# Local attention: the last chunk of queries as one item of all four head groups

### Which function is being tuned?

```python
DIM, NUM_HEADS, HEAD_DIM, WINDOW = 128, 16, 8, 32
EXT = WINDOW // 2
...
qkv = (x @ w_qkv.T + b_qkv).reshape(b, n, 3, h, hd).transpose(2, 0, 3, 1, 4)
...
dots = jnp.einsum('bhgqd,bhgkd->bhgqk', qw, kw) * SCALE
dots = jnp.where(valid[None, None, :, None, :], dots, -jnp.inf)
attn = jax.nn.softmax(dots, axis=-1)
out = jnp.einsum('bhgqk,bhgkd->bhgqd', attn, vw)
out = out.transpose(0, 2, 1, 3).reshape(b, n, c)
return out @ w_proj.T + b_proj          # added to x
```

### What does the change do?

The last chunk is one item of all four groups in place of four items, so there are 17 items. Its eight tiles (four groups of the 96-query tile, then four of the 32-query tile) stand side by side in buffers of 512 columns. Its rows come from eight `pick` events, two for each group, all in the step before its own. Tiles of equal width and key count are one instruction on DVE and ACT. The tile buffers are sized for eight tiles, among them `mt`, which POOL clears in the normalization ahead of the stage. `project` of the fourth chunk comes in the step of the merged item's `o`, ahead of it.

```diff
+        TPM = NG * (NLT - (NLC - 1) * TPI)
...
-        qs = sb("qs", [P, AHEAD, QI], F16)
+        qs = sb("qs", [P, AHEAD, CH], F16)
...
-        top16 = sb("top16", [P, 2, TPI, GH])
-        mt = sb("mt", [P, 2, TPI, GH, Q4], F16)
-        prob = sb("prob", [P, 4, 2, QI])
-        o = sb("o", [P, 3, QI])
-        rden = sb("rden", [P, TPI, GH])
+        top16 = sb("top16", [P, 2, TPM, GH])
+        mt = sb("mt", [P, 2, TPM, GH, Q4], F16)
+        prob = sb("prob", [P, 4, 2, CH])
+        o = sb("o", [P, 3, CH])
+        rden = sb("rden", [P, TPM, GH])
...
-        ITEMS = [(c, n) for c in range(NLC) for n in range(NG)]
+        ITEMS = [(c, (n,)) for c in range(NLC - 1) for n in range(NG)] + [(NLC - 1, tuple(range(NG)))]
         NI = len(ITEMS)
+        LAST_OF = [max(i for i in range(NI) if ITEMS[i][0] == c) for c in range(NLC)]
...
-        def runs(c):
-            us = list(tiles(c))
-            whole = [u for u in us if queries(u) == QT]
-            return [(0, len(whole), QT, P)] + [(u - us[0], u - us[0] + 1, queries(u), keys(u)) for u in us[len(whole):]]
+        def placed(i):
+            c, ns = ITEMS[i]
+            out, at = [], 0
+            for t in tiles(c):
+                for n in ns:
+                    out.append((len(out), n, t, at, queries(t), keys(t)))
+                    at += queries(t)
+            return out
+
+        def runs(i):
+            out = []
+            for y, n, t, at, w, kn in placed(i):
+                if out and out[-1][2:4] == (w, kn):
+                    out[-1] = (out[-1][0], y + 1, w, kn, out[-1][4], at + w)
+                else:
+                    out.append((y, y + 1, w, kn, at, at + w))
+            return out
...
-            c, n = ITEMS[i]
-            if n == NG - 1:
-                put("back", c)
+            if i == LAST_OF[ITEMS[i][0]]:
+                put("back", ITEMS[i][0])
...
-                put("pick", s + 1, 0)
-                put("pick", s + 1, 1)
+                for y in range(len(ITEMS[s + 1][1])):
+                    put("pick", s + 1, 0, y)
+                    put("pick", s + 1, 1, y)
...
+                c, n = ITEMS[s - 3][0], ITEMS[s - 3][1][0]
+                if c == NLC - 1:
+                    put("project", c - 1)
                 close(s - 3)
-                c, n = ITEMS[s - 3]
-                if n == 0 and c:
+                if n == 0 and 0 < c < NLC - 1:
                     put("project", c - 1)
...
                     if j == 0:
-                        pe.wait_ge(read, AT["pick", i, 1] + 1)
-                    for y, t in enumerate(tiles(c)):
-                        for w in range(queries(t) // WIN):
+                        pe.wait_ge(read, AT["pick", i, 1, len(ITEMS[i][1]) - 1] + 1)
+                    for y, n, t, _, many, _ in placed(i):
+                        for w in range(many // WIN):
...
-                    nc.vector.tensor_tensor(qs[:, i % AHEAD, 0:e_ - b], rows[:, n, 0, b:e_], bank.bitcast(F16)[:, 0:e_ - b],
-                                            ALU.add).then_inc(read, 1)
+                    for a_, e_, w, _, at, end in runs(i):
+                        b = placed(i)[a_][2] * QT
+                        last = nc.vector.tensor_tensor(
+                            qs[:, i % AHEAD, at:end].rearrange("p (n x) -> p n x", n=many),
+                            rows[:, ns[0]:ns[0] + many, 0, b:b + (end - at) // many],
+                            bank.bitcast(F16)[:, at:end].rearrange("p (n x) -> p n x", n=many), ALU.add)
+                    last.then_inc(read, 1)
...
-                    for a_, e_, w, _ in runs(c):
-                        last = nc.vector.tensor_tensor(heads[0:w, c % 2, a_:e_, n, :, :], o_rows[0:w, a_:e_, :, 0:HD],
+                    for a_, e_, w, _, _, _ in runs(i):
+                        to = heads[0:w, c % 2, a_:e_, ns[0], :, :] if len(ns) == 1 else heads[0:w, c % 2, a_ // NG, :, :, :]
+                        last = nc.vector.tensor_tensor(to, o_rows[0:w, a_:e_, :, 0:HD],
...
-            for a_, e_, w, kn in runs(c):
-                cols = slice(a_ * QT, (e_ - 1) * QT + w)
+            for a_, e_, w, kn, at, end in runs(i):
+                cols = slice(at, end)
                 last = nc.scalar.activation(prob[0:kn, S % 4, :, cols], psS[S % 2][0:kn, :, cols], ACT.Exp, scale=SC)
...
+            for y, n, t, at, w, kn in placed(i):
```

More of the change, by code:

```diff
@@ L324, in span, with width @@
             return (a, e) if kind == 0 else (a + 2 * EXT if c else 0, e + 2 * EXT)
-        def runs(c):
-            us = list(tiles(c))
-            whole = [u for u in us if queries(u) == QT]
-            return [(0, len(whole), QT, P)] + [(u - us[0], u - us[0] + 1, queries(u), keys(u)) for u in us[len(whole):]]
+        def placed(i):
[14 more added lines that the diff above has]
+            return out
+        def width(i):
+            return runs(i)[-1][5]
         VS = [range(a, min(a + TPC, NLT)) for a in range(0, NLT, TPC)]
@@ L355, in local_attention @@
                 put("v", y)
-        put("pick", 0, 0)
-        put("pick", 0, 1)
+        put("pick", 0, 0, 0)
+        put("pick", 0, 1, 0)
         FRONT = len(EVENTS)
@@ L376, in local_attention @@
             if s < NI:
-                c, n = ITEMS[s]
+                c, n = ITEMS[s][0], ITEMS[s][1][0]
                 if c + 1 < NLC and n < 2:
@@ L418, in events_pe @@
                 elif what == "pick":
-                    _, i, kind = EVENTS[u]
-                    c, n = ITEMS[i]
+                    _, i, kind, y = EVENTS[u]
+                    c, n = ITEMS[i][0], ITEMS[i][1][y]
                     b, e_ = span(c, kind)
@@ L447, in events_pe @@
                     pe.wait_ge(mt_ready, i + 1)
-                    for y, t in enumerate(tiles(c)):
-                        w = queries(t)
-                        last = nc.tensor.transpose(bank.bitcast(F16)[:, y * QT:y * QT + w],
+                    for y, n, t, at, w, _ in placed(i):
+                        last = nc.tensor.transpose(bank.bitcast(F16)[:, at:at + w],
                                                    mt[0:w, i % 2, y, :, :].rearrange("p j r -> p (j r)"), M.identH[0:w, 0:w])
@@ L454, in events_pe @@
                     i = EVENTS[u][1]
-                    c, n = ITEMS[i]
                     pe.wait_ge(o_out, i + 1)
-                    for y, t in enumerate(tiles(c)):
-                        w = queries(t)
-                        last = nc.tensor.matmul(bank[0:w, y * GH * RD:(y + 1) * GH * RD], o[:, i % 3, y * QT:y * QT + w],
+                    for y, n, t, at, w, _ in placed(i):
+                        last = nc.tensor.matmul(bank[0:w, y * GH * RD:(y + 1) * GH * RD], o[:, i % 3, at:at + w],
                                                 sel[:, :], start=True, stop=True)
@@ L463, in events_pe @@
                     c = EVENTS[u][1]
-                    pe.wait_ge(read, AT["o", c * NG + NG - 1] + 1)
+                    pe.wait_ge(read, AT["o", LAST_OF[c]] + 1)
                     for y, t in enumerate(tiles(c)):
@@ L524, in events_dve @@
                     i = EVENTS[u][1]
-                    c, n = ITEMS[i]
-                    b, e_ = span(c, 0)
+                    c, ns = ITEMS[i]
+                    many = len(ns)
                     if i >= AHEAD:
                         dve.wait_ge(scores, 2 * (i - AHEAD) + 2)
-                    nc.vector.tensor_tensor(qs[:, i % AHEAD, 0:e_ - b], rows[:, n, 0, b:e_], bank.bitcast(F16)[:, 0:e_ - b],
-                                            ALU.add).then_inc(read, 1)
+                    for a_, e_, w, _, at, end in runs(i):
[5 more added lines that the diff above has]
+                    last.then_inc(read, 1)
                 elif what == "o":
                     i = EVENTS[u][1]
-                    c, n = ITEMS[i]
-                    o_rows = bank[:, 0:TPI * GH * RD].rearrange("p (t j r) -> p t j r", t=TPI, r=RD)
+                    c, ns = ITEMS[i]
+                    o_rows = bank[:, 0:TPM * GH * RD].rearrange("p (t j r) -> p t j r", t=TPM, r=RD)
                     if i:
                         dve.wait_ge(read, AT["o", i - 1] + 1)
-                    for a_, e_, w, _ in runs(c):
+                    for a_, e_, w, _, _, _ in runs(i):
                         last = nc.vector.reciprocal(rden[0:w, a_:e_, :], o_rows[0:w, a_:e_, :, HD])
@@ L577, in score @@
                 pe.wait_ge(probs, S - 1)
-            for y, t in enumerate(tiles(c)):
-                w, kn = queries(t), keys(t)
+            for y, n, t, at, w, kn in placed(i):
                 for jj in range(2):
                     part = slice((2 * jp + jj) * Q4, (2 * jp + jj + 1) * Q4)
-                    last = nc.tensor.matmul(psS[S % 2][0:kn, jj, y * QT:y * QT + w], rows[part, n, 1, t * QT:t * QT + kn],
-                                            qs[part, i % AHEAD, y * QT:y * QT + w], start=True, stop=True)
+                    last = nc.tensor.matmul(psS[S % 2][0:kn, jj, at:at + w], rows[part, n, 1, t * QT:t * QT + kn],
```

(14 more changed lines are left out.)

### Where does the old version spend its time?

One profiled execution on the slowest core, in us unless ns is written; L12 is line 12 of the kernel. 1 busy time (PEld: TensorE's weight loads), 2 busy tenths in 40 slices (PEclk: granted clock), 3 DMA queues, 4 the chain that ended last, 5 costly groups with the idle time before them and its releaser, 6 DMA issues. The chain is left out here.

```text
span 2065.5 us, 33104 instructions
## 1 busy us (share of the span) xinstructions
PE 1827.9 (88%) x12722; PEld 731.9 (35%) x12722; DVE 1637.8 (79%) x2652; ACT 1186.5 (57%) x1621; POOL 348.8 (17%) x210
## 2 busy tenths in 40 slices
PE   5995555899999999999999999996988999996998
PEld 2663442333333333333333333223322222333665
DVE  6666976898888888888888888786798999874666
ACT  2331216776676676767767677552466677774222
POOL 3000003321322213222133131001500000001110
PEclk9996677999999999999999999998799999998999
DMA  1000000000000000000000000002000000000001
GB/s 54 3 2 12 0 18 25 1 1 1 1 1 1 1 1 1 1 1 1 1 1 1 1 1 1 1 1 70 1 1 1 1 1 2 1 2 2 16 24 29
DMA packets 11149, 14.68 MB, mean 7 GB/s; under 512 B 2160, under 2 KB 9072, under 8 KB 10480
## 3 DMA queue, kind: packets, MB, share of 16 engines
q1 hardware_dynamic: 10992, 12.56, 1.9%
HBM read 11.50 MB, written 1.05 MB: 6 GB/s over the span
## 5 line engine op out<-in xcount | busy, mean ns | idle before, releaser
L1242 DVE TENSOR_TENSOR ca_acc<-ca_acc,ca_prob 128x1024 f32<-128x1024 f32 x480 | 651.3, 1357 | 84.5 <-ACT ca_prob L1195 54.7
L1195 ACT ACTIVATE ca_prob<-ps,ca_shift 128x1024 f32<-128x1024 f32 x512 | 542.0, 1110 | 152.1 <-PE ps L1136 152.1
L1146 PE MATMUL ps<-ca_prob,ca_v 128*64 128x512 f32 x2048 | 496.3, 605 | 0.0
L1784 ACT ACTIVATE gq_prob<-ps 128x1024 f32<-128x1024 f32 (+3 forms) x320 | 273.2, 896 | 116.4 <-PE ps L1755 63.9
L1128 PE MATMUL ps<-ca_qhh,ca_kT 128*128 128x512 f16 x1024 | 270.7, 383 | 20.4 <-ACT ca_prob L1195 15.2
L1688 DVE TENSOR_REDUCE gq_part<-ps 128x1 f32<-128x512 f32 x384 | 240.9, 683 | 24.5 <-PE ps L1631 23.5
L1146 PEld LDWEIGHTS ps<-ca_prob,ca_v 128*64 128x64 f32 x2048 | 124.5, 136 | 256.5 <-issue 255.4
L1631 PE MATMUL ps<-gq_k,gq_qall 64*128 64x512 f16 (+3 forms) x640 | 192.1, 365 | 25.4 <-DVE gq_part L1688 14.4
L1082 POOL TENSOR_TENSOR ca_rnorm<-ca_norm,ca_minus_half 128x16 f32<-128x16 f32 x32 | 115.2, 3601 | 521.5 <-DVE ca_norm L1054 521.5
L1136 PE MATMUL ps<-ca_qlo,ca_kT 64*128 64x512 f16 x1024 | 156.3, 384 | 0.0
L1775 PE MATMUL ps<-gq_prob,gq_v 128*32 128x512 f32 (+3 forms) x1280 | 154.2, 555 | 0.5 <-ACT gq_o L1790 0.5
(11 more groups left out here) (274 smaller groups left out, 2329.8 us busy)
## 6 DMA issues: line engine op xcount, KB each, us to landing
ex_wgu<-in_mx_wgu SPq DMA_DIRECT2D x8, 256.0 KB, 2.7
ca_w<-in_ca_w SPq DMA_DIRECT2D x1, 1536.0 KB, 6.0
la_masks<-in_la_masks SPq DMA_DIRECT2D x1, 1040.0 KB, 5.2
x<-in_x SPq DMA_DIRECT2D x4, 256.0 KB, 3.6
gq_cos<-in_gq_cos SPq DMA_DIRECT2D x1, 1024.0 KB, 5.8
gq_sin<-in_gq_sin SPq DMA_DIRECT2D x1, 1024.0 KB, 7.0
ex_wd<-in_mx_wd SPq DMA_DIRECT2D x8, 128.0 KB, 2.7
out<-x SPq DMA_DIRECT2D x4, 256.0 KB, 2.5
```

The lines of the kernel that those rows point to most:

```text
L1146: last = nc.tensor.matmul(psO[c % 2][j * DH:(j + 1) * DH, :], v[n % 2][:, kt, j * DH:(j + 1) * DH], prob[:, G % HELD, j, :], start=(kt == ...
L1195: nc.scalar.activation(prob[:, G % HELD, :, :], psS[G % 2], ACT.Exp, bias=shift[:, 0:1], scale=1.0 / (K_UP * Q_UP)).then_inc(probs, 1)
L1242: nc.vector.tensor_tensor(a, a, prob[:, G % HELD, :, :], ALU.add).then_inc(added, 1)
L1784: nc.scalar.activation(prob[:, S % HELD, :, a:CH], psS[S % 2][:, :, a:CH], ACT.Exp, scale=SC).then_inc(probs, 1)
```

### How fast was the old version?

| what | before |
|---|---|
| median of 3 runs | 2074.27 us (2072.07 to 2074.87) |
| the profiled execution's own time | 2067.28 us |
| its span in the trace | 2065.5 us |
| PE busy | 1827.9 us (88%) |
| DVE busy | 1637.8 us (79%) |
| ACT busy | 1186.5 us (57%) |
| first instruction of local attention's own block | 26.86 us |
| first instruction of the next stage | 187.40 us |
| mean granted TensorE clock of the whole run | 0.943 |

### What did the forecast say?

No engine was taken as full; a chain of PE, DVE and ACT round trips bound the stage's end. 10.8 us gained, less 1.7 and 0.7 us, made net 8.4 us: 2066 us, 8 times in 10 between 2062 and 2071 us.

### Did it help?

The edit hardly moved the run time (-0.48%).

The changed kernel took 2063.27 us (median of 20 executions, 2060.29 to 2080.22), the kernel before 2073.91 us (20 executions, 2070.18 to 2083.23). The ratio is 0.9952 with a 95% interval of 0.9936 to 0.9969, so the change saves 0.3 to 0.6%, 10.6 us by the medians. In a later comparison on one chip it was 2060.61 us against 2076.15 us, ratio 0.9934 (0.9909 to 0.9960).

What follows compares the result with a forecast made beforehand.

Steps and rivals of the forecast that it cites:

- The new steps: End of local attention, first short item's maxima to last addition: 22.7 us in place of 33.5 us, so 10.8 us gained.
- The merged item's maxima: Merged item's own step, with as many maxima matmuls as a full item but no picks: about 5.2 us.
- its values and the turning back: Merged item's values and the turning back of chunk four: 5.5 us, from the 6.72 us step without its maxima.
- the projections and the drain: Projection, `o`, turning back and last projection one after another: 7.5 us of the 10.64 us drain.
- its turn and scores beside the values of the item before, 4.5 us: Merged item's turn and scores, beside the previous item's values: 4.5 us, the 5.2 us estimate's step without maxima.
- the 5.14 us step: Step of the kernel before, begun at 153.59 us, whose length the forecast used for the merged item's maxima.
- Six more picks in the step ahead: Six more picks in the step of 7.80 us, at DVE's pace of 0.28 us each: 1.7 us given back.
- The stretch of 7.80 us: Step of the kernel before in which the forecast placed the six more picks, 1.7 us.
- The larger clearing on POOL: Ahead of the stage, the cleared `mt` grows from 1280 to 2048 columns: 0.7 us more, paid in full.
- Everything later moves forward with unchanged length: Behind local attention, all later work was to start earlier by the net 8.4 us and keep its length.
- The feared way to a slower end: Picks pay whole round trips, 5.1 us, then PE at half clock: about 2079 us; chance of slower by over 0.2%: 0.03.
- The rival that the gain is the clock alone: Last steps of local attention: denser PE work keeps the granted clock up, giving the gain; posed with the experiments, no chance given.

### Why the prediction came out as it did

The main cause of the gain is the three pipeline steps that the change removes at the end of local attention. From the query sums of the last full item (DVE's `la_qs` of item 15) to the next stage, the kernel took 33.0 us before and 22.0 us after (21.6 us in a second profile), and that stretch lies wholly on the path, because the next stage begins only when it ends. With the other three groups of the last chunk left out, so that the steps are gone and nothing is widened, the stretch was 18.3 us; with two items of two groups in place of one of four it was 27.8 and 31.3 us, the first of them at a granted clock of 0.68, below the 0.71 before. So the time falls with the number of items, although each of the items left is wider, and with two items at 0.68 it did so without more clock.

- **The new steps: 22.7 us in place of 33.5 us, from the first short item's maxima to the last addition.** Measured: 23.4 us. The sum came out well because errors in it cancelled; one of its four terms was wrong. The merged item's maxima were put at 5.2 us (5.55 measured), its values and the turning back at 5.5 us (4.99), the projections and the drain at 7.5 us (6.47). The term that failed is "its turn and scores beside the values of the item before, 4.5 us": it took 6.41 us, and 6.29 us in a second profile. It had been read as the 5.14 us step, which ran at 0.93, less its maxima. In the merged item's step the clock fell behind the first scores: from them to the second scores, with the values of the item before between them, it took 3.14 us at a granted clock of 0.60, where the 5.14 us step took 1.98 us at 1.00. Leaving out the maxima saved almost nothing: to the first scores the step took 1.29 us against 1.46 us with maxima, as PE stood idle for 0.76 us until DVE had the query sums. With one group alone in the last item, that is narrower, the same step ran at the full clock and took 4.02 us; what of the 6.41 us is the clock and what the width was not isolated. The two terms behind it were too high by 0.5 and 1.0 us and made up for most of the 1.9 us.
- **Six more picks in the step ahead, 1.7 us.** Counted from the first pick's matmul to PE's next maxima, two picks took 0.71 us before (145.08 to 145.79 us) and eight took 2.05 us after (149.28 to 151.33 us), both at a granted clock of 1.00. So six more cost 1.34 us, 0.4 us less than forecast. The stretch of 7.80 us by which the forecast named their step begins only behind the two picks; nothing in the sum hung on that.
  Behind the picks the trace has what the forecast had not: from there to the last chunk's first maxima the same work took 7.80 us before, at a clock of 0.61, and 6.50 us after, at 0.74. That 1.30 us pays the picks back. It was 6.47 us in a second profile of the change and 6.80 to 8.96 us in six profiles with two or four picks; whether the eight picks bring the higher clock is not shown.
- **The larger clearing on POOL, 0.7 us.** Right: with the buffers alone changed, the block began 0.64 us later, counted from the normalization's start (19.81 against 19.17 us). In the profile of the change only 0.23 us of it can be seen (19.40 us), since PE's transposes there took 3.78 us in place of 4.20 us; in a second profile of it 0.57 us.
  The Trainium skill, SBUF — State Buffer, section "Who interferes with whom", says that a VectorE operation in a mode with two ports and a GpSimd operation hold a shared pair of ports one at a time, and names `tensor_scalar` among those that can. By that rule DVE's small operation waits until POOL's clearing ends, and the trace agrees: with the larger clearing a `tensor_scalar` of 16 columns stood for 7.70 us, until 18.93 us, and POOL's clearing of `la_v`, begun at 9.42 us, ended at 18.91 us.
- **Everything later moves forward with unchanged length.** Right within the spread: 1878.05 us before and 1877.13 us after, from the end of the stage to the end of the span, and 1875.1 to 1878.4 us over eight profiles.
- **The total.** 8.4 us were forecast, 10.6 us by medians were measured, with an interval of 6.4 to 13.3 us (0.0031 and 0.0064 of 2073.91 us). With its terms as measured the sum would be 8.1 us: 10.1 from the steps (33.53 less 23.42), less 1.3 for the picks and 0.6 for the clearing. The 1.3 us of clock behind the picks, which was not forecast, brings it to 9.4 us. That 8.4 us came so near is in part luck, as the errors of the terms cancelled; the rest of the difference is inside the spread of the executions.
- **The feared way to a slower end**, each pick paying a whole round trip and PE at the half clock behind it, did not come: the eight picks overlapped on PE and DVE (2.05 us in all). PE did fall to a granted clock of 0.55 for 3.8 us right behind them, but the merged item's maxima ran at 1.00 again.

The rival that the gain is the clock alone is out. With unused matmuls in the waits of the kernel before, the clock over that last stretch was 0.80, as after the change (0.79), and the stretch was still 34.5 us. By estimate the added matmuls took 6.7 us of it (half of the 13.49 us of 36 such matmuls); without all of that 27.7 us are left, 5.7 us more than after the change. And two items of two groups shortened the stretch by 5.2 us at a lower clock than before. A share of the gain may still be the clock: with 20 items the stretch was 33.0 us at 0.71 and, with the change's larger buffers, 35.5 us at 0.63, so a difference of 0.08, as between before and after, may be worth some 2.5 us of the 11, and by the run with the unused matmuls some 5.3 us at most. That share was not isolated.

What the merging saves besides steps is the number of instructions: eight pairs of exponentials at 0.43 us, 3.4 us, became two pairs at 1.07 us, 2.1 us. The Trainium skill, Perfetto Trace Analysis, section "Optimizing Scalar/DVE Operations", says that these engines pay an overhead for each instruction, and that larger operations can improve throughput if the engine is saturated. The trace agrees on the overhead, with that 1.3 us of ACT time, though ACT was not saturated here (busy for 7.43 of the 33.01 us before). How much of it lay on the path was not measured.

### What carries over to other kernels?

At the end of a software pipeline, small remainder items cost far more than their share of the work: here an item with about a quarter of the columns went through maxima and scores in a step of 4.9 us at the full clock (its values and transposing out were still a full item's), and a full item's step took some 6.5 us (the exponentials of two full items in a row began at 132.09 and 138.61 us). Put the remainders side by side until they fill a buffer, and count what the merged item gives back (3.4 to 3.7 us of width here), not only the steps saved. When kernels are compared, cut the trace at instructions that all of them have; parts that no change has touched then show how much of a difference is chance.

### What did the runs show of the hardware?

The same 2161 matmuls of the first fifteen items took 118.5 us at a mean granted clock of 0.96 and 136.0 us at 0.79, with 119.5, 120.9, 122.7, 124.0, 127.9 and 128.0 us in the other profiles, at 0.93, 0.93, 0.90, 0.90, 0.87 and 0.87. This spread of 17.6 us lies in code that is the same in all of them, is larger than the gain studied, and comes with the clock that PE was granted; what made the clock fall in one execution and not in another, no run here shows. Single executions of one kernel lay up to 20 us apart after the change (2060.29 to 2080.22 us) and up to 25 us before it (2064.78 to 2090.03 us in one comparison). The longest of these executions had a lower mean clock than the shortest over the whole run (0.933 against 0.945 after, 0.931 against 0.944 before), but in which stage they lost it is not shown.
